# Four graph layers on 16 graphs: new interleaving orders for all engines, and the scaling of feed-forward weights moved from GpSimd to VectorE

**Profile.** One profiled execution on the slowest core, in us unless ns is written; L12 is line 12 of the kernel. 1 busy time (PEld: TensorE's weight loads), 2 busy tenths in 40 slices (PEclk: granted clock), 3 DMA queues, 4 the chain that ended last, 5 costly groups with the idle time before them and its releaser, 6 DMA issues.

```text
span 3245.3 us, 46246 instructions
## 1 busy us (share of the span) xinstructions
PE 3162.3 (97%) x15136; PEld 2360.9 (73%) x15136; DVE 2135.0 (66%) x6818; ACT 2103.1 (65%) x3589; POOL 1677.6 (52%) x3832
## 2 busy tenths in 40 slices
PE   7899999999999999999999999999999999999998
PEld 5877677777776776868677676769677767777765
DVE  5686474767765675676757565848756767766565
ACT  6675457768856767867584575478648556785443
POOL 3157463653475465373636546723745645456562
PEclk9899999999999999999999999999999999999999
DMA  6000000010000000000000000010000000000000
GB/s 202 1 1 1 1 20 14 7 33 27 1 1 22 12 20 14 7 27 8 27 1 7 27 1 1 27 39 1 7 26 1 1 30 24 14 1 7 7 7 20
DMA packets 44163, 56.48 MB, mean 17 GB/s; under 512 B 4112, under 2 KB 33680, under 8 KB 43920
## 3 DMA queue, kind: packets, MB, share of 16 engines
q1 hardware_dynamic: 43920, 53.51, 5.1%
HBM read 45.11 MB, written 8.39 MB: 16 GB/s over the span
## 4 chain that ended last, share of the span: by engine, by line
PE 73%; POOL 9%; DVE 8%; ACT 7%; issue 2%; DMA 0%; SPq 0%; DVEq 0%; POOLq 0%; ACTq 0%
PE ring L879 62%; PE ring L874 9%; POOL norm_c L704 2%; DVE Z L1084 1%; POOL norm_c L706 1%; DVE stats L1062 1%; ACT Z L824 1%; DVE V L1094 1%; POOL norm_c L701 1%; POOL HX L753 1%; POOL HX L751 1%; POOL norm_c L702 1%; ACT L841 1%; POOL Z L730 1%; PE ring L899 1%
## 5 line engine op out<-in xcount | busy, mean ns | idle before, releaser
L879 PE MATMUL ring<-HX,Z 128*128 128x257 f32 x3072 | 699.9, 381 | 6.7 <-ACT Z L819 3.9
L879 PE MATMUL ring<-Z,FW 128*128 128x512 f32 x1536 | 691.6, 592 | 0.6 <-ACT G L841 0.6
L879 PEld LDWEIGHTS ring<-HX,Z 128*128 128x128 f32 x3072 | 574.9, 190 | 106.6 <-issue 13.2
L701 POOL TENSOR_TENSOR norm_c<-mv,c_eps 128x1 f32<-128x1 f32 x640 | 140.3, 219 | 965.8 <-DVE mv L1064 808.1
L778 ACT ACTIVATE G<-G,norm_c 128x256 f32<-128x256 f32 x384 | 230.2, 600 | 447.2 <-POOL norm_c L706 446.4
L879 PEld LDWEIGHTS ring<-Z,FW 128*128 128x128 f32 x1536 | 280.5, 190 | 281.2 <-issue 268.6
L704 POOL TENSOR_TENSOR norm_c<-norm_c,c_half 128x1 f32<-128x1 f32 x640 | 365.6, 571 | 0.0
L879 PE MATMUL ring<-FW,V 128*128 128x256 f32 x1536 | 362.9, 379 | 0.0
L730 POOL TENSOR_TENSOR Z<-Z,MT 128x512 f32<-128x512 f32 x256 | 293.2, 1174 | 126.9 <-ACT Z L812 126.7
L879 PEld LDWEIGHTS ring<-FW,V 128*128 128x128 f32 x1536 | 291.8, 190 | 39.7
L1154 DVE RECIPROCAL rden<-ring 128x1 f32<-128x1 f32 x640 | 103.2, 161 | 301.1 <-PE ring L879 292.9
(11 more groups left out here) (122 smaller groups left out, 6123.1 us busy)
## 6 DMA issues: line engine op xcount, KB each, us to landing
V<-in_adj SPq DMA_DIRECT2D x16, 1024.0 KB, 5.4
X<-in_x SPq DMA_DIRECT2D x64, 128.0 KB, 2.2
out<-G SPq DMA_DIRECT2D x64, 128.0 KB, 1.7
FW<-in_L_gnn_W SPq DMA_DIRECT2D x6, 1024.0 KB, 9.4
V<-in_L_gnn_W SPq DMA_DIRECT2D x16, 256.0 KB, 2.8
V<-in_L_gnn_attn SPq DMA_DIRECT2D x16, 256.0 KB, 3.1
W<-in_L_gnn_W SPq DMA_DIRECT2D x2, 512.0 KB, 7.4
s_row<-in_L_gnn_attn_w SPq DMA_DIRECT2D x6, 128.0 KB, 8.2
```

The source lines that it names most:

```text
L701: pool.tensor_tensor(c[:, 0, t:t + 1], mv[u][:, t, 1:2], c_eps[:, :], ALU.add).then_inc(s_pool, 1)
L879: ins = pe.matmul(b, left, right, start=(k == 0), stop=(k == len(lhs) - 1))
```

**Starting point.**

| | before |
|---|---|
| median of three runs | 3245.24 us (3242.24 to 3246.5) |
| profiled execution, its own time | 3247.05 us |
| its span in the trace | 3245.3 us |
| mean granted TensorE clock | 0.994 |
| ScalarE, GpSimd busy | 2103.1 us, 1677.6 us |
| 140 to 162 us: TensorE busy, granted clock | 16.21 of 22 us, 0.68 |
| one VectorE multiply by a column, 128x512 (line 1170) | 0.42 us |
| one VectorE operation on one column, 128x1 (line 1134) | 0.16 us |

**Computes.**

```python
for l in range(attn_w.shape[0]):          # 3 layers
    si = x @ attn_w[l, :d]
    sj = x @ attn_w[l, d:]
    scores = si[:, :, None] + sj[:, None, :] + attn_b[l]
    ...                                   # leaky_relu, mask, softmax
    agg = jnp.einsum('bij,bjd->bid', attn, x)
    h = layernorm(x + agg, g1[l], beta1[l])
    ff = jax.nn.gelu(h @ W1[l] + b1[l], approximate=False) @ W2[l] + b2[l]
    x = layernorm(h + ff, g2[l], beta2[l])
```

**Modification.** Two things change. Every string of `MERGES` is replaced by another, with the same steps of each unit in the same order within the unit; the strings come from a replay of the kernel off the chip, in which GpSimd's operations on columns now wait for VectorE too. And `fold3` is no longer a step of GpSimd: VectorE multiplies `FW1` by `g1` at the end of its own `fold3`, and TensorE's `up` waits for VectorE's result.

```diff
@@ -217,7 +217,7 @@
 RESULTS = {
     "SP": {"load": (), "fetch": (), "projections": (), "store": ()},
     "POOL": {"mask": ("ones1", "mask"), "stat": ("added", "root", "rstd"), "xbias": ("xbias",), "bias2": ("bias2",), "veil": ("veil",), "ones2": ("ones2",),
-             "sum": ("sum",), "fold3": ("scaled",), "hres": ("mul", "hres"), "x": ("mul", "x"), "unmask": ("unmask",)},
+             "sum": ("sum",), "hres": ("mul", "hres"), "x": ("mul", "x"), "unmask": ("unmask",)},
     "ACT": {"maskT": ("maskT",), "norm": ("norm",), "turn": ("turn",), "values1": ("values1",), "lift": ("lift",),
             "soft": ("soft",), "place": ("place",), "elu_exp": ("elu_exp",), "turn1": ("turn1",),
             "values2": ("values2",), "up": ("up",), "hT": ("hT",), "haT": ("haT",), "out_exp": ("out_exp",)},
@@ -233,115 +233,115 @@
 MERGES = {
-    "SP": ("0011111000222220000000000222222122221111111110000000000222222222211111111110000000000222222222210111"
-           ...
-           "110001100110000222222222200100000000111111111222220100001111"),
-    "POOL": ("0011100110222220012000000000020000012222000022200002112112222111222211222200010000110100001111000110"
-           ...
-           "11100000001011111111000111110010101000001111100000111111111111"),
-    "ACT": ("0001011100010111200122000220000001221111101121000010022111100011111102200202000001111112011120222222"
-           ...
-           "001111111101000011101100001101000110000000011101010011110100111000111100011110011011111111111111"),
-    "PE": ("abklefopabclenwharcfwplijknhewabkvhgutivhgmlkiheiswqchejoixkojalfpakgvxvwxvafafexvafafxvafwxveaheqwe"
-           ...
-           "opfjmcadghfjhefhefkidgbhendgabkplmafojkpdaojcplojplmninkojnon"),
-    "DVE": ("0011111000022222010000000111111100020000211121112000000000111111222211100111000002222220000002220000"
-           ...
-           "10010101110000101111111000000111111111111111111"),
+    "SP": ("0000011111222220100000001001111111122222222221010001100110011001122222222220000001000011111111122222"
+           ...
+           "222220000000000111111111122022222222000000000111112022020200"),
+    "POOL": ("0000110111222221002000001000001111200002222110000100100111112222211112222011110000022020002002222000"
+           ...
+           "2222222000000000000222000000002222222220000022222000000000000"),
+    "ACT": ("0000000011110012000112202120000011110000112211111000211110000000000000220002221112002022221222200020"
+           ...
+           "220000000000202220202002220220222002222222200002202200002000022000000002220022200000000220002000"),
+    "PE": ("abcdenohabcdnwepqclnomipcbtngicbhvligbntagaehrvtgagsujifwseniocutfgustxgefxtfetxuhftshfghwuoiotvxtmi"
+           ...
+           "bhqfewsrtxaxvuxvuxgcrtqvuhrtcagfbextcabesqhbegchbvdadewcdvhch"),
+    "DVE": ("0000011011122022200000001111011110000000001200000000022211000022211211000101222200202022200002220002"
+           ...
+           "02202000022200000000222220000000000020200220000"),
 }
@@ -732,14 +732,6 @@
                     pool.wait_ge(*product("turn1", u, (T - 1,), g))
                     ones = G[u][:, 0:R].rearrange("p (t d) -> p t d", d=D + 1)[:, :, D:D + 1]
                     pool.memset(ones, 1.0).then_inc(s_pool, 1)
-                elif name == "fold3":
-                    pool.wait_ge(s_w, 16 * len(loads))
-                    pool.wait_ge(*product("fold3", u, n, g))
-                    for l in range(LAYERS):
-                        for k in range(KC):
-                            ins = pool.tensor_scalar(FW1[:, l, k, :], FW1[:, l, k, :], g1col[:, l, k:k + 1], 1.0,
-                                                     ALU.mult, ALU.mult)
-                    ins.then_inc(s_pool, 1)
                 elif name == "hres":
                     l, t = n
                     if t == 0:
@@ -957,7 +949,7 @@
                     ins.then_inc(s_pe, 1)
                 elif name == "up":
                     l, f = n
-                    b = begin(by("ACT", "turn", u, (l + 1, T - 1), g), by("POOL", "fold3", 0, (), 0))
+                    b = begin(by("ACT", "turn", u, (l + 1, T - 1), g), by("DVE", "fold3", 0, (), 0))
                     product_of(b[:, :], [FW1[:, l, k, f * P:(f + 1) * P] for k in range(KC)],
                                [HT(u, l + 1, k) for k in range(KC)])
                 elif name == "down":
@@ -1040,7 +1032,12 @@
                             dve.wait_ge(s_fold, folds)
                     dve.tensor_tensor(fb1col[:, :, :], fb1col[:, :, :],
                                       bank("fold3", u, n, g)[:, 0:LAYERS * FC].rearrange("p (l f) -> p l f", f=FC),
-                                      ALU.add).then_inc(s_dve, 1)
+                                      ALU.add)
+                    for l in range(LAYERS):
+                        for k in range(KC):
+                            ins = dve.tensor_scalar(FW1[:, l, k, :], FW1[:, l, k, :], g1col[:, l, k:k + 1], None,
+                                                    ALU.mult)
+                    ins.then_inc(s_dve, 1)
                 elif name == "mask":
                     dve.wait_ge(s_adj[u], 16 * (g + 1))
                     for t in range(T):
```

More of the change, by code:

```diff
@@ L285 @@
-    "PE": ("abklefopabclenwharcfwplijknhewabkvhgutivhgmlkiheiswqchejoixkojalfpakgvxvwxvafafexvafafxvafwxveaheqwe"
[L286 to L293, removed]
-           "dapmvlbaghmlbgfbiefchorulanchgarmdfkxwqbtvukhgabvtkuhgqjvdsuwpafcbdughqdvkwptbexwifcdjmoipnstjepgvsa"
-           "jxmgfqbuaulukthgvrquthsvjmwtkfhagdbusfxqgmtxbvwtvqhgcutvbulxvmwxtviswrnwuwxacwrvweqvtxbwkmqvtxjgqsmn"
-           "lxjoasuvxoljaosunplragnkmplawrvsugravhcebvlofilexbnmacpjvgichdenwkxlunwkpljimnkgpdimnkpakjkodkmpikrw"
-           "inrdekoivmkbtoipoebpnapoepjpfkaholmjcvaohlubcnaghdbsunifgkivxtrmwafxsljqmnghsqgdrucnptqwrkufxdigjflg"
-           "fcehabdonkhirdhefcitafagjpktvgebigelgevgepkegbnwuwqthsfexgitchudcvwedaexfabctufwhabctfeoxarsdfegxibc"
-           "lfuwhasbfewhqcrtfwijexclvqghrufasoxjmlnkqxwrnulasvthqcxtgxrexfiktoqklbexnoqkdruxnwacdrehbfqstamxrfst"
-           "qxbgvquvchruqfrtegrttkrxvulgxsxrindvxgvsvrpeqtnqwsrpedqosjifuptsegbflichuwdijgvmkplqwvrmkhqwfbdqechw"
-           "vrtuspuqosuqvrtposuavjlhwkuqnjlxwkmavjdopcuqvrwptkeavpkjixeolkfhbaeglkdnhjeglpfegadfekbhbgitbfkudbxw"
-           "mqhluotovioelkjhnaoelbhfagmdcbpnolmcrpkdipfebdikpofibdfsgdajfgmkblfbgubfgikbdhbmvhcaljhlncagcgbhlfis"
-           "wbhfboshnlbhqusvbwlqpmspnjdwmapcfojmpdaknwruxkqdvwrmpklafgepkrdcqngxdukojidfpclewjivcptejionkxurtqwn"
-           "spveqwcxvuqwsxfrtruarwcrxfrleaospfrmqsbadgsvxrqedgcvxqmlgsfxqsbxmtagxtuxdpkmpnriwtjsunhgsuqrknhwqusw"
-           "bvsvthavwvrklehqwjnstxwamkrfdhgbesavctxbuqnkwlpruqnkwdhbeigvsdhjminkordpekqvrtgxcxuqnxuirtgcnpmgijlc"
-           "fheablagkbaobafhbaelcgcfxrcamlwvhbiselonpbqjcukblovcjdochaenjlwspefbtocmpfbcnagvaedaxrdgfdeqcdxbcwuq"
-           "lpgeajgcfglpufbsfgpbfdibedgvakbuhdgfirehlwvirclupgfablkmponablspgvijlpaegchfjieoshnmipnbwsedhbkioqek"
-           "daokokvxsvwjupktapnsipgmlciminipjglkunihjodcmnqrxwmvtqjkmpbgfdqkmhbgfthibgfkmpljgnicoujvikopluvjicuo"
-           "ptvrqsuosxlushusvjqwtxmkfrqurgutpnuqkjuolhonalonkjehiloenkbhadgengcjegchalnbeglchinjmolcopalopnjmcal"
-           "opfjmcadghfjhefhefkidgbhendgabkplmafojkpdaojcplojplmninkojnon"),
@@ new lines @@
+    "SP": ("0000011111222220100000001001111111122222222221010001100110011001122222222220000001000011111111122222"
+           "222220000000000111111111122022222222000000000111112022020200"),
+    "POOL": ("0000110111222221002000001000001111200002222110000100100111112222211112222011110000022020002002222000"
+           "0000011111111111100011111101100000000111000001100111011110001111111100000200002210000011111112211112"
+           "2211111222200000022211211222211222222220222200002202200020222000011011010022211100002221212111122220"
+           "0000122111212211100000000000000011122222211111111100000111111001100000000010000112111111111222211112"
+           "1122211222222222222112111011100011110001010010121220222220002222002222222200000111011122222222222222"
+           "1222222101110000111111111000002000011212210020011110000222222200000000222002200000000001111111111110"
+           "0022222121110000011110000000001000111111111110001111111021000020000222222220020001221211122222221121"
+           "0000011112202222221212211122222222201111100010200000000022220000200020202222000022222222010000001111"
+           "0001101010120111120222212112101222211100002222200010000110000000011111111122222011121000111100000000"
+           "0000011100011211001111102222111121111222222212111120222000102122210000011110000222221022100012112000"
+           "0222222222220001100000110100010000000022222222222200000221222222110001100001111120011110020222201220"
+           "1012122211112222200000000000011111000002222211121111111100000111101111111121111022220000111212211112"
+           "0200222200001002222110002222110110010011112111112222222222222222222000000000000000000002222222222222"
```

(94 more changed lines are left out.)

32 lines of the change are left out of this document (removed).

**After the run.** The kernel needs nearly the same time, 0.16% less.

| | before | after |
|---|---|---|
| median (22 runs each) | 3245.48 us | 3240.44 us |
| range of the runs | 3242.24 to 3249.31 us | 3238.08 to 3242.93 us |
| span of the profiled execution | 3245.3 us | 3238.6 us |

The ratio is 0.9984, with a 95% interval of 0.9978 to 0.999: the changed kernel is 5 us faster, a third of the 15 us that were forecast. The page of the kernel after, part 1, beside the earlier trace rows: engine, busy us, share of the span, instructions.

What follows compares the result with a forecast made beforehand. The prediction took TensorE, busy 3162.3 of 3245.3 us, to bound the kernel. From 3245 us it took 2 us for the start, 3 for the end and 10 for the middle: 3230 us, range 3204 to 3257 us.

Steps and rivals of the forecast that it cites:

- The start: Unit 0's tiles and first weights requested before unit 1's 1.5 MB, some 5 us; behind other limits counted as 2 us gained.
- The middle: Some 50 us of TensorE idle time in short waits between start and end; a fifth, 10 us, expected to go.
- What bounds the kernel: TensorE, busy 3162.3 of 3245.3 us; only its 83 us idle and the low clock's cost could be won.
- the low clock of 140 to 162 us: TensorE's slow stretch there, said to cost 0.32 of 22 us, 7 us; named as winnable, not in the sum.
- The scaling counts nothing: Weight preparation: about 5 us of multiplies added to VectorE, 3 to 5 us given back by its unslowed chains; counted 0.
- The end: TensorE's last steps alternate between two units where they were nearly all of one; 3 us gained.
- The reason given for the middle: The short waits come from the order of steps, and the new order reckons with waits of GpSimd; 10 us.

**Why the prediction was right in direction and wrong in size.**

The forecast was 3230 us, 15 us faster; measured were 3240.44 us, 5 us faster. Two of its terms failed. The start, booked as 2 us of gain, cost 2 to 3 us. The middle, booked as 10 us taken out of TensorE's idle time, brought 7.4 us in the profiles, and hardly out of idle time: there the idle time fell by 2.8 us and the busy time by 4.3 us, of which some 3 us are products that no longer ran at half clock. The main cause of the gain is one place that the forecast did not see, a jam on VectorE at 1736 to 1757 us, which the new orders don't have: in the part of the work that holds it TensorE lost 17.6 us before and 2.7 us after.

In what follows, an amount of work is the time that TensorE's products up to that point take back to back at full clock (3095.2 us in all), and what it lost is the time that had passed at this point less that work.

**What bounds the kernel: right for TensorE, too narrow for what could be won.** It named TensorE's idle time of 83 us, and beside it only the low clock of 140 to 162 us, which stayed. TensorE was busy 3157.2 of 3238.6 us afterwards. Between the two profiles, 6.7 us apart, its idle time fell by 1.7 us and its busy time by 5.1 us.

**The scaling counts nothing: right as far as the runs can tell.** It said that VectorE's 5 us of multiplies would be paid for by its own preparation, no longer slowed by GpSimd. In the changed kernel the preparation fell from 10.9 to 4.4 us and the multiplies took 5.9 us. With the scaling moved and the old orders kept, the kernel took 3248.13 us against 3245.61 us, a ratio of 1.0007 whose interval (0.9998 to 1.0016) holds 1, and TensorE's wait at this step was 6.5 us instead of 5.0 us. A cost of up to 5 us is not excluded; a gain is not there.

**The end, 3 us: nearly right.** The last 25.3 us idled 7.0 us instead of 10.1 us; from 3050 us of work to the end TensorE lost 2.2 us less. That the cause is the alternation of two units was not tested by itself.

**The start, 2 us faster: wrong, and this term even turned round.** Unit 0's tiles and the first weights did come earlier, and TensorE was 4.7 us ahead after the first 10 us of work. But it gave that back. One wait for VectorE to fold the first attention weights grew from 1.0 to 4.2 us. From 40 to 175 us the waits for ScalarE rose from 2.7 to 10.8 us, more than the 5.0 us wait for VectorE's prepared weights that was gone from there. After 200 us of work TensorE was 2.8 us behind. With the old orders for the first 355 us and the new ones behind them, the kernel took 3238.49 us, against 3241.11 us with the new orders throughout and the scaling on GpSimd in both. An earlier first product had been taken for an earlier stage.

**The middle, a fifth of 50 us of idle time, or 10 us: too large, and from the wrong source.** From 200 to 3050 us of its work TensorE lost 7.4 us less than before. Busy time for these same products (TensorE, weight loads, VectorE, ScalarE, GpSimd), kernel before and kernel after:

```profile
254.00:3188.30 2934.30, 2889.33 (x13621) 2141.98 (x13620) 1927.03 (x6104) 1911.40 (x3233) 1573.51 (x3591) 1.00 0.04 13
256.60:3183.80 2927.20, 2885.01 (x13619) 2142.33 (x13618) 1913.94 (x6093) 1929.36 (x3246) 1566.26 (x3587) 1.00 0.04 13
```

TensorE idled 45.0 us before and 42.2 us after, so not a fifth but a sixteenth of the idle time went. Its busy time fell by 4.3 us, from 2889.3 to 2885.0 us. By the clock records 12.7 us of this busy time ran at 1.2 GHz before and 6.8 us after; at half speed that makes 3.0 us of the 4.3 us (an estimate), and the rest was not separated. The forecast had put what the clock costs in the middle at nothing.

Two parts stand against each other in it. The larger is the jam: three units needed VectorE at once, TensorE paused for 7.2 us in three waits and then ran 10.2 us at half clock. Between 1500 and 1750 us of its work TensorE lost 17.6 us before and 2.7 us after, 14.9 us less; it idled 11.1 us there before and 0.9 us after. This is no accident of one profile: three kernels with the old orders at this place lost 17 to 18 us in this part (before, the scaling alone moved, score sums cut elsewhere), and three with the new orders under 3 us (after, the new orders alone, the old start with the new rest).

In the rest of the middle TensorE lost 7.5 us more. What it waits for there is mostly ScalarE. In the window of 200 to 3180 us its waits for the normalisation and GpSimd's columns fell from 7.4 to 2.0 us and those for VectorE from 18.4 to 8.6 us, but those for ScalarE's other steps rose from 18.3 to 33.3 us. One such place is 1219 to 1245 us of the changed kernel, where units 0 and 1 run their head attention side by side and TensorE lost 5.9 us. Busy time of 1230 to 1240 us, engines as above:

```profile
1230.00:1240.00 10.00, 8.06 (x64) 7.23 (x64) 9.58 (x41) 10.00 (x19) 1.24 (x2) 1.00 0.00 0
```

ScalarE was busy all 10 us, VectorE 9.6, and TensorE idled 2.

**The reason given for the middle** was that an order which reckons with GpSimd's waits has fewer of them. In the window of 200 to 3180 us the waits behind GpSimd's columns did fall, by 5.4 us, but TensorE's whole idle time in that window fell by only 1 us (2980 us less 2934.1 us busy before, less 2935.1 us after), since the waits for ScalarE rose. The columns themselves became no quicker; the power function of a column, quiet at 0.55 us, in the changed kernel:

```profile
L704 POOL TENSOR_TENSOR norm_c<-norm_c,c_half 128x1 f32<-128x1 f32 x640 | 369.5, 577 | 0.0
```

It was 571 ns in the mean before. So by this mean GpSimd's columns are held up as much as they were, and only what stands behind them changed. Whether the new assumption of the replay found the better order, or another draw would have done so too, no run here tells; that the jam is gone may be luck.

**What stays open.** That the jam's loss belongs to that place and is not merely shifted is shown by the kernel with the old start and the new rest, which idles 2.5 us from 1500 to 2000 us like the changed one and was the fastest of all. That VectorE's load causes it is shown for a part only: with 12 of its score steps around the jam cut to 8 elements, 5.2 us of work ahead of the last pause, the loss there fell by 3.1 us (3243.22 against 3246.40 us, ratio 0.9991, interval 0.9982 to 1.0001), and with 12 such steps cut elsewhere the time stayed (3246.39 us). The rest is put down to the chain around it (GpSimd's additions and masks, ScalarE's exponentials, the half clock), which is not shown. An attempt to reorder 28 steps in the jam made the kernel 6 us slower (3251.88 us); in its trace TensorE's moved products left VectorE without work for 4.8 us, and the pauses there grew from 7.2 to 11.4 us.

**What to carry to other kernels.**

When one engine is busy 97% and its order is chosen by a replay, look for the few places where several streams want the same second engine at once; here one place of 20 us was worth more than the whole change. Book a start or an end as gained only at a later common point of the work, since the lead of the first product was gone after 200 us of it. A new order of everything should be priced as what is freed at the worst place, less what other places pay: here 15 us less 7 us in the middle. And a cluster of pauses should be priced with the low clock behind it: here 7.2 us of pauses were followed by 10.2 us at half clock.

**What the runs showed of the hardware.**

**VectorE and GpSimd slow each other in some operations and not in others.** Beside GpSimd's multiplies, VectorE's sum over a product of two SBUF tiles took 1.28 us instead of 0.43 us, and the column addition 0.95 us instead of 0.16 us; in the jam such a sum took up to 1.36 us. The maxima, which read one tile from PSUM and one from SBUF, took 0.68 us also beside GpSimd's masks. VectorE's timeline of the kernel before:

```profile
1747.59 0.69 DVE L1094 CUSTOM_DVE_ANT_0 V<-ring,MN 128x512 bf16<-128x512 f32 x1
...
1748.76 0.47 DVE L1084 CUSTOM_DVE_ANT_0 Z<-HX,s_row 128x257 bf16<-128x257 f32 x1
...
1749.15 1.36 DVE L1084 CUSTOM_DVE_ANT_0 Z<-HX,s_row 128x257 bf16<-128x257 f32 x1
```

The Trainium skill, in "SBUF — State Buffer", section "Who interferes with whom", says that a VectorE instruction with two SBUF inputs contends with a GpSimd instruction that reads SBUF, and one with at most one SBUF input outside the two-port modes does not. The rows agree, but not every such instruction was held up: between the slow ones VectorE's 128x256 multiply of two SBUF tiles (line 1038 of the kernel before) took 0.41 us beside GpSimd's multiplies and 0.42 us without them.

**A fully busy TensorE lost its clock.** During the 96 products of one column each it was busy 5.00 of 5.00 us throughout, and its clock fell to half all the same. Kernel before:

```profile
125.00:130.00 5.00, 5.00 (x31) 4.38 (x29) 0.76 (x4) 5.00 (x13) 0.00 (x0) 1.00 0.01 3
130.00:135.00 5.00, 5.00 (x41) 5.00 (x40) 0.00 (x0) 1.73 (x5) 0.00 (x0) 0.85 0.00 0
135.00:140.00 5.00, 5.00 (x25) 5.00 (x25) 0.00 (x0) 0.00 (x0) 0.00 (x0) 0.50 0.00 0
```

By the clock record of the two traces it stayed at 1.2 GHz for 17.07 us in both kernels, the longest such stretch of either. At half speed that is 8.5 us (an estimate), and in the kernel before the wait of 5.0 us for VectorE came behind it.

**The loss repeats itself.** With the same order of steps the lost time grew by the same amount in different kernels: 3.2 to 3.3 us from 3000 to 3050 us of work in the three kernels that end in the new order, 4.5 us in each of the five that end in the old one. What differed between such kernels were short stretches of half clock: the part from 1000 to 1250 us of work lost 6.5 us in the profile of before and 4.8 us with the scaling alone moved.
